# Convolution stage of a decoder layer: transposed input loaded in f32, two inverse combinations accumulated in PSUM, GpSimd arithmetic moved to VectorE, query product one block ahead

### Which function is being tuned?

```python
x = x + attn(layernorm(x)); x = x + xattn(ctx, ctx, layernorm(x)); x = x + ffn(layernorm(x))
# attn, for x of shape (1, 4096, 512), 8 heads of 64:
q = elu(x @ wq + bq) + 1;  k = elu(x @ wk + bk) + 1
z = 1 / (einsum(q_heads, mean_over_tokens(k_heads)) + 1e-6)
kv = einsum('bhnd,bhne->bhde', rope(k)_heads, x_heads) / sqrt(n)
out = einsum('bhnd,bhde->bhne', rope(q)_heads, kv) * z
lepe = conv1d(x, lepe_w, taps=3, 'SAME') + lepe_b
return out + lepe
```

### Which lines change?

- ScalarE also copies the transposed normalised x from PSUM, in f32, into a ring of two tiles in stage A. SyncE stores it in a new DRAM tensor, and TensorE's next transposes wait for these copies. The convolution stage loads it, halo included, in one transfer per block.
- All four transforms and all four rotation products are VectorE's. GpSimd keeps only a DMA issue per block.
- The convolution's bias row enters PSUM by one matmul for each of products 0 and 1.
- Products 4 and 5 accumulate on top of 0 and 1 in PSUM, and 6 and 7 on top of 2 and 3, in four banks. Each product needs one recombination of one tile, eight per block instead of twelve.
- Query product, ELU, rotation and split of block n+1 are placed inside block n. Block 0's stand ahead of the loop. TensorE's order in a block is: denominators, two attention products, two query tiles of the next block, two attention products, two query tiles, eight convolution products.

The diff, cut to its core (of the longer removed pieces, which stand above, only "..." is left):

```diff
+        d["xT_full"] = nc.dram_tensor("xT_full", (C, N + 2 * EDGE_FULL), F32, kind="Internal").ap()
...
+        a_full_ring = [Carve(top.at + 2 * C + k * T).f32(T) for k in range(2)]
...
-        CONV_BANKS = (4, 5, 7, 4, 5, 7, 4, 5)
+        CONV_BANKS = (4, 5, 6, 7, 4, 5, 6, 7)
...
-        b_cos = [b.f32(2, T) for _ in range(2)]
-        b_sin = [b.f32(2, T) for _ in range(2)]
+        b_cos = b.f32(2, T)
+        b_sin = b.f32(2, T)
+        b_sel = b.f16(P)
+        b_l16 = (b.f16(C), b.f16(C))
...
+            def store_full(n, j):
+                sp.wait_ge(a_full, HEAD + 4 * n + j + 1)
+                sp.dma_start(xT_full_v[:, j, bass.ds(n * T + EDGE_FULL, T)], a_full_ring[j % 2]).then_inc(a_fstore[j % 2], 16)
             def store_xT(n, u):
+                store_full(n, 0)
+                store_full(n, 1)
                 sp.wait_ge(A.lo, HEAD + 4 * n + 4)
                 for k in range(2):
                     sp.dma_start(xT_v[k][:, :, bass.ds(n * T + EDGE, T)], a_xT[u][k]).then_inc(a_store[u], 16)
+                store_full(n, 2)
+                store_full(n, 3)
...
+            def load_full(n):
+                sp.dma_start(b_x32, xT_full_v[:, :, bass.ds(n * T + EDGE_FULL - 1, HALO)]).then_inc(b_full_load, 16)
...
                     if not (last and u):
-                        sp.wait_ge(b_rope, HEAD + 2 * n)
                         sp.wait_ge(b_store[1 - u], HEAD + 16 * (i + u))
                         load_b(n + 1, 1 - u)
-                        sp.wait_ge(b_qps, HEAD + 4 * n + 4)
-                        sp.wait_ge(b_sum, HEAD + 4 * n + 4)
-                        load_xT(n + 1)
+                        sp.wait_ge(b_vd, HEAD + 4 * n + 4)
+                        load_full(n + 1)
+                    if not last:
+                        sp.wait_ge(b_rope, HEAD + 2 * n + 4)
+                        load_tabs(n + 2)
+                        load_xT(n + 2)
...
+            def full(n, j):
+                act.wait_ge(a_fstore[j % 2], HEAD + 16 * (2 * n + j // 2))
+                act.wait_ge(A.lo, HEAD + 4 * n + j + 1)
+                nc.scalar.activation(a_full_ring[j % 2], bank[4 + j][:, :], ACT.Copy).then_inc(a_full, 1)
             A.scalar_sd(act, 1)
+            full(0, 0)
+            full(0, 1)
...
                     if more:
+                        full(n + 1, 0)
+                        full(n + 1, 1)
+                    if more:
                         act_a(n + 1, 0)
+                        full(n + 1, 2)
                         act_a(n + 1, 1)
+                        full(n + 1, 3)
...
+            for t in range(4):
+                act_b(0, t)
+            q_hi(0)
             def body_b(i, last):
                 for u in range(2):
                     n = 2 * i + u
...
+                    more = not (last and u)
+                    v_hi(n, 0)
+                    if more:
+                        act_b(n + 1, 0)
+                    v_hi(n, 1)
+                    if more:
+                        act_b(n + 1, 1)
+                        act_b(n + 1, 2)
+                    v_hi(n, 2)
+                    if more:
+                        act_b(n + 1, 3)
+                    v_hi(n, 3)
                     act.wait_ge(f_store, HEAD + 16 * n)
                     act.wait_ge(f_load, 16 * n + 16)
                     nc.scalar.activation(f_signs, f_raw, ACT.Sign).then_inc(f_sign, 1)
                     nc.scalar.activation(f_raw, f_raw, ACT.Abs).then_inc(f_abs, 1)
                     act.wait_ge(f_sign, HEAD + n + 1)
                     act.dma_start(d["signs"][bass.ds(n, 1)].rearrange("g p n -> (g p) n"), f_signs).then_inc(f_store, 16)
-                    v_hi(n, 3)
-                    if not (last and u):
-                        v_hi(n + 1, 0)
-                        v_hi(n + 1, 1)
+                    if more:
+                        q_hi(n + 1)
...
             def transform(n, k):
-                dve.wait_ge(b_sum, HEAD + 4 * n + 4)
-                nc.vector.tensor_tensor(b_v32[k], d2, d1, (ALU.add, ALU.subtract)[k]).then_inc(b_vd, 1)
+                dve.wait_ge(b_full_load, 16 * n + 16)
+                dve.wait_ge(b_vlo, HEAD + 4 * n + k - 1)
+                left, right = ((d2, d1), (d2, d1), (d0, d2), (d1, d3))[k]
+                nc.vector.tensor_tensor(b_v32[k % 2], left, right,
+                                        ALU.add if k == 0 else ALU.subtract).then_inc(b_vd, 1)
             def v_lo(n, k):
                 dve.wait_ge(b_vhi, HEAD + 4 * n + k + 1)
                 nc.vector.tensor_tensor(b_V[k][1], b_v32[k % 2], b_V[k][0], ALU.subtract).then_inc(b_vlo, 1)
-            def transforms(n):
-                transform(n, 0)
-                transform(n, 1)
-                v_lo(n, 0)
-                v_lo(n, 1)
+            def elu_b(n, t):
+                dve.wait_ge(b_acts, HEAD + 4 * n + t + 1)
+                if t == 0:
+                    dve.wait_ge(b_qlo, HEAD + n)
+                nc.vector.scalar_tensor_tensor(out=b_q[:, t, :], in0=b_exp[t % 2], scalar=1.0, in1=b_relu[t % 2],
+                                               op0=ALU.min, op1=ALU.add).then_inc(b_qdone, 1)
+            def turn_even(n):
+                dve.wait_ge(b_qdone, HEAD + 4 * n + 4)
+                dve.wait_ge(b_tabs, 32 * n + 32)
+                dve.wait_ge(b_aps, HEAD + 4 * n)
+                dve.wait_ge(b_zps, HEAD + n)
+                nc.vector.tensor_tensor(b_ec, b_q[:, 0:2, :], b_cos, ALU.mult)
+                nc.vector.tensor_tensor(b_os, b_q[:, 2:4, :], b_sin, ALU.mult).then_inc(b_mdve, 1)
+            def turn_odd(n):
+                nc.vector.tensor_tensor(b_oc, b_q[:, 2:4, :], b_cos, ALU.mult)
+                nc.vector.tensor_tensor(b_es, b_q[:, 0:2, :], b_sin, ALU.mult).then_inc(b_mdve, 1)
+            def rope_even(n):
+                dve.wait_ge(b_mdve, HEAD + 2 * n + 1)
+                nc.vector.tensor_tensor(b_qr[:, 0:2, :], b_ec, b_os, ALU.subtract).then_inc(b_rope, 1)
+            def rope_odd(n):
+                dve.wait_ge(b_mdve, HEAD + 2 * n + 2)
+                nc.vector.tensor_tensor(b_qr[:, 2:4, :], b_oc, b_es, ALU.add).then_inc(b_rope, 1)
+            def q_lo(n):
+                dve.wait_ge(b_qhi, HEAD + n + 1)
+                nc.vector.tensor_tensor(b_q16[1], b_q, b_q16[0], ALU.subtract).then_inc(b_qlo, 1)
             def gather(n, u, k):
                 dve.wait_ge(b_mps, HEAD + 8 * n + k + 1)
                 if k < 2:
-                    dve.wait_ge(b_xb, HEAD + 4 * n + 4)
-                else:
+                    dve.wait_ge(b_aadd, HEAD + 4 * n + 2 * k + 2)
+                elif k >= 4:
                     dve.wait_ge(b_mev, HEAD + 8 * n + k - 1)
...
+                e = (1, 0, 0, 1)[k // 2]
+                tile = b_x[u][:, 2 * (k % 2) + e, :]
+                nc.vector.scalar_tensor_tensor(out=tile, in0=bank[CONV_BANKS[k]][:, :],
+                                               scalar=(-1 if k >= 6 else 1) / WS, in1=tile, op0=ALU.mult,
+                                               op1=ALU.add).then_inc(b_mev, 1)
+            def heads_out(n, u, pair):
+                for t in (2 * pair, 2 * pair + 1):
+                    z = b_z[:, t, :].rearrange("p (h o) -> p h o", o=1).to_broadcast([P, NH, DH])
+                    dve.wait_ge(b_aps, HEAD + 4 * n + t + 1)
+                    dve.wait_ge(b_aadd, HEAD + 4 * n + t - 1)
+                    nc.vector.tensor_tensor(b_t[t % 2].rearrange("p (h c) -> p h c", h=NH),
+                                            bank[2 + t % 2][:, :].rearrange("p (h c) -> p h c", h=NH),
+                                            z, ALU.mult).then_inc(b_tstep, 1)
+                for t in (2 * pair, 2 * pair + 1):
+                    dve.wait_ge(b_tstep, HEAD + 4 * n + t + 1)
+                    nc.vector.tensor_tensor(b_x[u][:, t, :], b_x[u][:, t, :], b_t[t % 2], ALU.add).then_inc(b_aadd, 1)
+            dve.wait_ge(b_lhi, HEAD + 1)
+            lo_part(b_l16[1], b_lrow, b_l16[0], WS).then_inc(b_llo, 1)
+            dve.wait_ge(b_llo, HEAD + 1)
+            nc.vector.tensor_copy(b_l16[1][0:1, :], b_l16[0][0:1, :]).then_inc(b_llo, 1)
+            for t in range(4):
+                elu_b(0, t)
+            turn_even(0)
+            turn_odd(0)
+            rope_even(0)
+            rope_odd(0)
+            q_lo(0)
             dve.wait_ge(f_zero, HEAD + 2)
             def body_b(i, last):
                 for u in range(2):
                     n = 2 * i + u
...
+                    more = not (last and u)
                     dve.wait_ge(b_zps, HEAD + n + 1)
-                    nc.vector.tensor_scalar(b_den, bank[6][:, 0:SUB * NH].rearrange("p (s h) -> p s h", s=SUB), 1e-6,
+                    nc.vector.tensor_scalar(b_den, bank[1][:, 0:SUB * NH].rearrange("p (s h) -> p s h", s=SUB), 1e-6,
                                             None, ALU.add).then_inc(b_zstep, 1)
                     dve.wait_ge(b_zstep, HEAD + 2 * n + 1)
```

(188 more changed lines are left out.)

14 lines of the change are left out of this document (6 added, 8 removed).

### Where does the old version spend its time?

One profiled execution on the slowest core, in us unless ns is written; L12 is line 12 of the kernel. 1 busy time (PEld: TensorE's weight loads), 2 busy tenths in 40 slices (PEclk: granted clock), 3 DMA queues, 4 the chain that ended last, 5 costly groups with the idle time before them and its releaser, 6 DMA issues.

```text
span 2386.9 us, 31097 instructions
## 1 busy us (share of the span) xinstructions
PE 2226.3 (93%) x11244; PEld 1070.0 (45%) x11244; DVE 1637.9 (69%) x2459; ACT 694.0 (29%) x1017; POOL 698.2 (29%) x469
## 2 busy tenths in 40 slices
PE   6787899898999989999999999999999999999998
PEld 3444444344545434444444444444444444444443
DVE  7887999998344295773948659295683965556663
ACT  3342233232233222222222223222222222323231
POOL 4666655643000042240413315042240421111110
PEclk9997999899999999999999999999999999999999
DMA  7433323442110000100001010010100210101000
GB/s 253 141 105 126 117 106 132 150 147 99 68 57 15 4 1 1 36 1 19 18 1 36 1 37 1 1 36 1 36 1 8 99 40 36 35 35 35 35 36 36
DMA packets 70334, 127.73 MB, mean 54 GB/s; under 512 B 5191, under 2 KB 30285, under 8 KB 69197
## 3 DMA queue, kind: packets, MB, share of 16 engines
q1 hardware_dynamic: 67772, 113.63, 13.8%
q0 software_dynamic: 1152, 8.39, 1.0%
q10 hardware_dynamic: 1296, 4.20, 0.4%
HBM read 88.39 MB, written 37.81 MB: 53 GB/s over the span
## 4 chain that ended last, share of the span: by engine, by line
PE 64%; DVE 19%; issue 7%; ACT 1%; DVEq 0%; ACTq 0%
PE bank L160 14%; PE bank L161 13%; PE bank L162 13%; PE bank L1813 9%; PE bank L1799 9%; DVE arena L1370 5%; DVE arena L1182 2%; DVE arena L1200 2%; PE bank L1613 1%; PE bank L225 1%; DVE arena L1375 1%; DVE arena L1205 1%; DVE stats L187 1%; DVE arena L1157 1%; DVE arena L1227 1%
## 5 line engine op out<-in xcount | busy, mean ns | idle before, releaser
L160 PE MATMUL bank<-arena 128*128 128x512 f16 (+1 forms) x2456 | 905.8, 374 | 91.1 <-DVE arena L1182 42.7
L161 PE MATMUL bank<-arena 128*128 128x512 f16 (+1 forms) x2456 | 904.7, 373 | 0.0
L162 PE MATMUL bank<-arena 128*128 128x512 f16 (+1 forms) x2456 | 902.4, 373 | 0.0
L160 PEld LDWEIGHTS bank<-arena 128*128 128x128 f16 x2456 | 241.3, 99 | 397.8 <-DVE arena L1377 74.6
L162 PEld LDWEIGHTS bank<-arena 128*128 128x128 f16 x2456 | 240.6, 99 | 283.5 <-issue 17.9
L1341 DVE TENSOR_TENSOR arena<-arena 128x512 f32<-128x512 f32 x184 | 134.0, 728 | 329.1 <-ACT arena L981 328.9
L161 PEld LDWEIGHTS bank<-arena 128*128 128x128 f16 x2456 | 240.6, 99 | 262.3 <-issue 16.1
L800 POOL TENSOR_TENSOR arena<-arena 128x512 f32<-128x512 f32 x184 | 256.9, 1396 | 316.1 <-ACT arena L986 315.4
L1370 DVE TENSOR_TENSOR arena<-arena 128x512 f32<-128x512 f32 x200 | 283.0, 1418 | 4.5 <-issue 4.2
L986 ACT ACTIVATE arena<-arena 128x512 f32<-128x512 f32 x200 | 125.9, 631 | 461.7 <-DVE arena L1370 460.6
L981 ACT ACTIVATE arena<-bank,key_bias 128x512 f32<-128x512 f32 x200 | 137.3, 686 | 363.3 <-PE bank L162 363.2
(11 more groups left out here) (167 smaller groups left out, 2161.0 us busy)
## 6 DMA issues: line engine op xcount, KB each, us to landing
arena<-x SPq DMA_DIRECT2D x32, 1024.0 KB, 7.1
x<-arena SPq DMA_DIRECT2D x16, 1024.0 KB, 4.3
arena<-ffn_w POOLq DMA_DIRECT2D x8, 1024.0 KB, 5.2
out<-arena SPq DMA_DIRECT2D x8, 1024.0 KB, 4.3
arena<-ctxT SPq DMA_DIRECT2D x6, 1024.0 KB, 5.1
arena<-xT_hi SPq DMA_DIRECT2D x8, 514.0 KB, 8.2
arena<-xT_lo SPq DMA_DIRECT2D x8, 514.0 KB, 9.2
arena<-cos SPq DMA_DIRECT2D x8, 512.0 KB, 4.1
```

The costliest lines, as they stand in the source:

```text
L160: pe.matmul(out, w[0], x[0], start=first, stop=False)
L161: pe.matmul(out, w[0], x[1], start=False, stop=False)
L162: return pe.matmul(out, w[1], x[0], start=False, stop=last)
```

### How fast was the old version?

| what | before |
|---|---|
| time, median of 3 runs (range) | 2391.61 us (2384.4 to 2391.63) |
| span of the profiled execution | 2386.9 us |
| busy over the span: PE, DVE, ACT, POOL | 93%, 69%, 29%, 29% |
| stage A | 0 to about 221 us |
| convolution stage, first query matmul to last recombination | 221.5 to 584.8 us |
| busy between 300 and 360 us: PE, DVE, ACT, POOL | 54.06, 57.48, 20.62, 29.06 us of 60 |
| granted TensorE clock, 240 to 600 us | 0.89 to 0.94 of full speed |
| TensorE's waits on VectorE's recombination (L1182), all of stage | 42.7 us in 8 waits |

### What was expected?

VectorE, slowed by GpSimd, was taken to bound the convolution stage, then TensorE. Stage: 20 + 13.5 + 263 + 27, together 324 us against 363.3, 39 less; 4 us back in stage A; forecast 2356 us, range 2342 to 2374.

### Did it help?

New time over old: 0.9882, so faster.

| what | before | after |
|---|---|---|
| time, median (range) | 2391.07 us (2384.4 to 2391.63) | 2361.03 us (2360.12 to 2364.54) |
| ratio after to before, 95% interval | | 0.9882 [0.9868, 0.9896] |
| span of the profiled execution | 2386.9 us | 2362.9 us |
| busy over the span: PE, DVE, ACT, POOL | 93%, 69%, 29%, 29% | 94%, 66%, 30%, 21% |
| first query matmul (stage A ends there) | 221.5 us | 227.4 us |

Both medians are of four runs; with the fourth, the time before is 2391.07 instead of 2391.61 us. The change makes the kernel 30 us faster.

What follows compares the result with a forecast made beforehand.

Steps and rivals of the forecast that it cites:

- The main cause: Convolution stage: GpSimd working beside VectorE slows its operations; without GpSimd's arithmetic TensorE becomes the limit, 37.6 us per block against 44.25.
- One reading: L1204 and L1205, same operation and size: 3.37 us beside GpSimd's products, 1.23 for the other.
- The block's price: One convolution-stage block after the change: TensorE's work 37.1 us with two bias matmuls, taken as 37.6 us.
- VectorE close behind: VectorE's work per convolution-stage block after the change: about 34 to 35 us, against TensorE's 37.6.
- The stage's sum: Whole convolution stage: 324 us after the change, against 363.3 before, so 39 us less.
- The chain ahead of the loop: Block 0's activation, ELU, rotation and split, no longer covered by other work: about 13.5 us.
- The seven blocks: Seven convolution-stage blocks of 37.6 us each: 263 us.
- The first query: Query of block 0 at the start of the convolution stage: about 20 us.
- The last block: Last block of the convolution stage, without a query: 27 us.
- Stage A: Four PSUM copies per block on a mostly idle ScalarE, and waits on the ring's stores: 4 us given back.

### Why was the prediction right, and which terms were off?

**The main cause holds.** The prediction was 2356 us, 35 less than before; 2361.0 were measured, 30 less. It said that VectorE bounds the stage because GpSimd works beside it, and that with a quiet GpSimd TensorE becomes the limit. A block of the convolution stage fell from 44.25 to 36.8 us. Eight GpSimd additions per block, put into the changed kernel on data that nothing reads, raised a block to 46.7 us and the kernel from 2361.0 to 2430.8 us. The other way round, the kernel with GpSimd's work moved, but with the old order of the query and the old twelve recombinations, took 2356.3 us against 2390.6 of the kernel before. That run also kept the f32 input, the bias by matmul and the fourth PSUM bank, so their share of its 34 us is not shown. VectorE got more operations and still finished sooner: an addition, subtraction or product of 128x1024 f32 takes 1.22 us alone and 2.9 to 3.4 beside GpSimd.

One reading was looser than the prediction had it. Of the two equal VectorE products that it compared, 1.23 and 3.37 us in the kernel before, the fast one also ran beside GpSimd, but it had begun first and kept its 1.23 us; the slow one began while GpSimd's product ran:

```profile
333.24 1.23 DVE L1204 TENSOR_TENSOR arena<-arena 128x1024 f32<-128x1024 f32 x1
333.36 3.31 POOL L776 TENSOR_TENSOR arena<-arena 128x1024 f32<-128x1024 f32 x1 [0.79 <-DVE arena L1200]
334.38 3.37 DVE L1205 TENSOR_TENSOR arena<-arena 128x1024 f32<-128x1024 f32 x1
```

In these traces operations with one input in PSUM kept their time beside GpSimd: a head product took 0.69 us inside a burst of additions. Most operations with both inputs in SBUF were lengthened, and so was a short copy with a single SBUF input: 1x512 took 1.86 us beside a burst and 0.28 with GpSimd quiet. The Trainium skill, "SBUF — State Buffer", section "Who interferes with whom", says that a VectorE instruction with two SBUF inputs contends with a GpSimd instruction that reads SBUF, and that one with at most one SBUF input does not unless it runs in a 2-port mode, in which it takes the port pair shared with GpSimd; it lists such modes for copy and cast. The traces agree in the main; none shows the mode in which the copy ran. Of the 2-port modes the page adds that whoever issues first holds the shared ports for the whole instruction and the other is blocked; no run here shows where inside an operation the wait falls. The Trainium skill, "Perfetto Trace Analysis", section "Optimizing Scalar/DVE Operations", warns that offloading operations between VectorE and GpSimd might not help, since they share an SBUF read port; here taking GpSimd's arithmetic back to VectorE, in the run just told, made the kernel 34 us faster.

**The block's price was right.** 37.6 us were forecast, with TensorE as the limit, and 36.8 measured, with TensorE busy 59.65 of 60 us at a granted clock of 1.00. "VectorE close behind" was right too, and closer than its idle time suggests. Four more recombinations per block, 2.4 us of VectorE's time, made the changed kernel 17.6 us slower (2378.6 us) and a block 2.1 us longer. VectorE's idle 3.3 us per block are waits for ScalarE's activations of the next block's query, at fixed places in its order, and they stayed as long as before. With the query in its own block the same four operations cost 10.5 us (2345.9 to 2356.3).

**The stage's sum was 5 us short: 324 forecast, 329.4 measured.** The chain ahead of the loop (activation, ELU, rotation, split) was right: 13.5 forecast, 13.3 measured. The seven blocks were put at 263 us and took 260.0, the first of them 39.0. The first query was put at 20 us and took 22.8, of which 8.1 were a wait: the convolution's bias row was loaded behind 2 MB of other data, and ScalarE waits for it before it activates anything. With the bias row loaded first the same matmuls took 13.2 us without a wait. So the 20 us were too much for the work, and it was luck that they covered most of a wait that the prediction did not name. The last block was put at 27 us and took 31.5 behind its denominators: with no query to run meanwhile, TensorE waits 3.2 us for the transforms and then runs at the lower of its two clocks (0.50 granted from 532 to 536 us).

**Stage A cost 5.9 us, not 4, and not for the reason given.** The prediction took the four PSUM copies per block as work for a mostly idle ScalarE and blamed waits on the ring's stores; the trace has one such wait of ScalarE, 2.8 us. Two of the copies, 1.1 us, stood in ScalarE's order ahead of the activation of the next block's first key tile, and VectorE's waits for that activation grew from 10.7 to 16.6 us over seven blocks. With the activations moved ahead of the copies the stage ended 6.3 us earlier, traffic and stores unchanged. The same run also loaded the bias row first, and the kernel took 2345.8 us.

**What the prediction didn't ask is which part of the change pays.** It took the change as one. The query a block ahead was carried as neutral in the loop and as a cost at its ends, which is what it was: with the query back in its own block the kernel took 2345.9 us, 15 us less than the change, at the same 36.8 us per block. Added one after another, the 30 us of the change are thus about 34 for GpSimd's move (with the f32 input, the bias by matmul and the fourth bank) and 10 for the fewer recombinations, less 15 for the query's place. In the traces the stage goes from 363.3 to 321.2, 312.2 and 329.4 us by the same steps. The shares hang on the order of the steps: with the query already a block ahead, the fewer recombinations are worth 17.6 us, and with twelve recombinations the query's place costs 22.3. The repairs together (query back in its block, activations ahead of the copies, bias row first) were not run.

### What carries over to other kernels?

Where VectorE is the limit and GpSimd computes beside it, compare the same operation on the same shape beside GpSimd and alone. Here the ratio was 2.4 to 2.8 for 128x1024, and work given back to VectorE shortened the stage. Running work a block ahead did not pay here, because no wait inside the loop needed it: its chain stood bare at the first block and its cover was missing at the last. An engine's idle time is not slack as such. Ask at which places of its order it lies, and whether the work to be added can stand there.

### What did the runs show of the hardware that was not expected?

In a burst of GpSimd additions of 128x1024, VectorE operations with both inputs in SBUF that followed one another took 1.7 us more each, whether they had 512 or 1024 elements per partition (2.38 us instead of 0.69, 2.91 instead of 1.21). In these rows the loss went with the number of operations and not with their size. The additions came every 2.4 us (19.27 us for eight) and lengthened a block by 9.9 us, about half of the time that GpSimd was busy. VectorE at 93% in its busiest window (55.76 of 60 us) was so near the limit that 2.4 us more per block cost 2.1.
